# Other order numbers for a two-layer kernel on one core: the quantizer and the second rotary step change places, and fewer waits on shared PSUM banks

## The chip, the cores and the metric

The kernel runs on one core of a Trainium2 chip. The time is the device time of one execution in microseconds (us); several executions are made, and their median is what is compared. The trace is from one more execution of the same program, taken by the hardware profiler.

Engines are called as the profile calls them: PE is TensorE (PEld its weight loads), DVE is VectorE, ACT is ScalarE, POOL is GpSimd, SP is SyncE, which here only issues transfers.

## The reference, cut to what matters

Thirty-two sequences of 512 tokens with 256 features pass through two layers. In outline, with the parts that this case speaks of:

```python
# layer 0, per sequence (x is L0_attn_hidden)
xn = layernorm(x)
x2 = xn + global_latent_attn(rmsnorm(xn))       # 16 heads, causal: q, k -> rotary -> qk-norm -> softmax
s  = x2 + local_gqa_attn(rmsnorm(x2))           # the same with a window of 64 keys
h  = xn @ hadamard                              # "had" in the kernel
q  = clip(round(h / scale), -8, 7) * scale      # scale = max|h| / 7 of each token: the quantizer
x  = x + s * silu(q @ ternary(weight).T)        # "ffn" and the gate
# layer 1, per sequence
z  = layernorm(x)
u  = z @ B ; hs = scan(lam, u)                  # complex linear recurrence: u0 and u1, scans
s  = real(hs @ C) + z * D_skip                  # out0 and out1
x  = x + s * silu(moe(z))                       # 8 experts, one for each token, with a capacity
```

The first part of the kernel goes as far as `s` of layer 1 and the router of `moe`, which sends each token's row to a slot of its expert; the experts run over the slots afterwards. `u`, `hs` and `B`, `C` are complex, held as real and imaginary parts; the scan works on values that are turned by `cosT` and `sinT`, so that it is real.

## The kernel before, in words

**Two parts.** The first part, `pipeline`, takes the 32 sequences through everything up to the router in *turns*: one turn does each stage of a sequence once, with the stages of four neighbouring sequences laid over each other (FRONT works two sequences ahead, GATE and GLOBAL one, BETWEEN and LOCAL are at the current one, ENDING, BACK and RECUR one behind). Twenty-eight of these turns are a loop of 14 iterations with two turns each; the turns before and after it are written out. The second part runs the experts and is the same in both kernels.

**What orders a turn.** Each engine gets its own list of instructions. The stages are generators that yield a *tick*, and `weave` sorts their pieces by it. Attention gives the beat: one step of a head group and a key block each few ticks, global attention first, local attention behind it. The side work gets its tick from two tables: `PLAN` for PE, `WHEN` for all other engines. PE's side uses (a projection `p0_0`, a transpose `xT0`, an output `o0_1`, `had0`, `u1_0`, `out0`, ...) also get a PSUM bank from `PLAN`: sorted by tick, they take banks 0, 1 and 4 of `work` in turn. A use may start when the use before it on the same bank has been copied away, which the semaphore counts `taken` tell; `bank`, `taken_at` and `free_at` work this out from the table. So a number in `PLAN` moves a piece of PE's work, and by that also says whose copy it waits for.

**The lines that the steps speak of** (numbers of the kernel before):

- PE: L882 scores, L909 probabilities times values, L917 transposes of the weighted sums, L824 transposes (xT, yT, zT, and a0/a1 of the attention output), L834 all projections (p, had, ffn, o, out), L991 the recurrence inputs u0 and u1, L852 and L863 transposes of k and q, L966 transposes of the quantized values.
- ACT: L1153 exponentials of the scores; L1101 and L1102 logarithm and exponential of a reciprocal root, for the statistics of a layernorm (`sc<-mv`) or the qk-norm (`nrm`); L1185 copy of half of xT; L1138 and L1139 the high parts of q.
- DVE: L1494 to L1499 the quantizer's scale and products for a half of h (a reduction over 512 elements, two steps on 128x2 elements at L1496 and L1497, two products that copy PSUM away), L1506 and L1507 its rounding over 1024 elements; L1394 to L1410 sums, products and scaling for rotary and qk-norm, L1416 and L1417 the low parts of q and k; L1637 to L1655 the recurrence (four products that copy u out of PSUM, a turn, two scans, four products); L1447 and L1449 division by the softmax sum; L1459 copies of the transposed attention output; L1464 residual sums; L1481 copies of transposes; L1426 and L1433 copies of transposed k and q.
- POOL: L680 the two rotary products (`rope_half`), L715 and L722 causal and window masks on the probabilities, L734 the skip product, L744 scatters of rows to the slots, L757 and L758 half of the products behind the scan (`u_hid`).

The quantizer, rotary and recurrence work of FRONT and RECUR falls at the passage from global to local attention, ticks 30 to 50.

Of the kernel before, what the change touches and what calls it, by code (L numbers as in the profile page):

```python
# [154 lines left out]
class Chain:  # L155
# [21 lines left out]
    (ENDING, {"a1_0": 9, "a1_1": 6, "o1_0": 11, "o1_1": 14}),  # L177
    (GLOBAL, {"a0_0": 42, "a0_1": 40, "o0_0": 43, "o0_1": 45}),
    (BETWEEN, {"yT0": 0, "yT1": 4, "p1_0": 2, "p1_1": 5, "p1_2": 8, "p1_3": 10, "k1": 23, "q1_0": 24, "q1_1": 26, "q1_2": 26, "q1_3": 28}),
    (GATE, {"ffn0": 10, "ffn1": 13}),  # L180
    (BACK, {"zT0": 22, "zT1": 21, "logit": 23, "count": 24}),
    (RECUR, {"u0_0": 24, "u0_1": 24, "u1_0": 37, "u1_1": 36, "out0": 51, "out1": 57}),
    (FRONT, {"xT0": 11, "xT1": 12, "p0_0": 20, "p0_1": 22, "p0_2": 25, "p0_3": 30, "had0": 30, "had1": 30, "k0": 46, "q0_0": 49, "q0_1": 49, "q0_2": 49, "q0_3": 52, "qT": 39}),
# [13 lines left out]
}  # L197
# [1599 lines left out]
```

## Time and profile before

| | us |
|---|---|
| three runs | 5168.84, 5161.93, 5164.05 (median 5164.05) |
| the profiled execution: time | 5171.58 |
| its span from first to last instruction | 5169.8 |
| PE busy | 4281.0 (83%) |
| DVE busy | 3140.9 (61%) |
| ACT busy | 2334.1 (45%) |
| POOL busy | 2294.5 (44%) |

The loop of 28 turns lies between 361 and 3702 us of the span; the two turns in the rows further down are one that begins near 2534 and ends near 2653. Busy shares are means over two parts with different limits, so they say little of a turn; what an engine waits for inside one says more.

### The profile page before, as it was taken

To read this page: it belongs to the slowest core of one execution; us is meant where nothing else is said; L and a number is where in the kernel's file an instruction comes from. 1 tells how busy PE (TensorE), PEld (TensorE's weight loads), DVE (VectorE), ACT (ScalarE), POOL (GpSimd) and SP (SyncE) were. 2 spreads that over 40 slices of the span, in tenths; PEclk is the share of its full clock that TensorE was granted. 3 is DMA by queue.
4 is the path that set the end of the run, shared out by engine and by line. 5 is a ranking of instruction groups with operands and counts; after the bars stand their busy time and mean duration, and the time that the engine had idled before them with its cause. 6 is when DMAs were issued, how large, how long until landed. Compare 5 with 4: busy or idle time off the path is not lost. (4 is left out here: it accounts for less than half of the span.)

```text
span 5169.8 us, 82599 instructions
## 1 busy us (share of the span) xinstructions
PE 4281.0 (83%) x25352; PEld 2470.2 (48%) x25352; DVE 3140.9 (61%) x5652; ACT 2334.1 (45%) x5098; POOL 2294.5 (44%) x2578
## 2 busy tenths in 40 slices
PE   4788887878787887888787887888876999999997
PEld 2444444444444444444444444444444666666665
DVE  4567676767666666767676766667663344343433
ACT  3555554445455454545444444545531333333333
POOL 1344444444444444444444444444452555555454
PEclk8898898888898898888888888889877999999999
DMA  9100000000000000000000000000002444444443
GB/s 289 56 21 26 26 22 22 26 22 22 22 25 27 22 22 22 30 22 24 24 22 22 21 22 30 22 22 22 26 21 74 142 121 133 122 116 131 119 123 81
DMA packets 238035, 279.64 MB, mean 54 GB/s; under 512 B 33549, under 2 KB 216911, under 8 KB 237520
## 3 DMA queue, kind: packets, MB, share of 16 engines
q1 hardware_dynamic: 202192, 197.48, 12.7%
q0 software_dynamic: 35328, 75.89, 5.5%
q8 instruction: 251, 4.11, 0.3%
q14 instruction: 264, 2.16, 0.1%
HBM read 167.43 MB, written 126.75 MB: 57 GB/s over the span
## 5 line engine op out<-in xcount | busy, mean ns | idle before, releaser
L1153 ACT ACTIVATE probs_all<-score 128x384 f32<-128x384 f32 (+2 forms) x2560 | 1127.2, 504 | 1343.4 <-PE score L882 1341.6
L715 POOL TENSOR_SCALAR_AFFINE_SELECT probs_all<-probs_all 128x512 f32<-128x512 f32 x1024 | 763.0, 745 | 1967.2 <-ACT probs_all L1153 1963.5
L909 PE MATMUL work<-probs_all,v_sb 128*32 128x192 f32 (+4 forms) x8192 | 705.4, 414 | 105.0 <-issue 94.4
L882 PE MATMUL score<-qT,kT 64*128 64x384 f16 (+2 forms) x2560 | 558.8, 366 | 214.6 <-ACT probs_all L1153 208.4
L882 PEld LDWEIGHTS score<-qT,kT 64*128 64x128 f16 x2560 | 152.9, 94 | 709.1 <-ACT probs_all L1153 438.8
L991 PE MATMUL work<-zT,bT 128*128 128x512 f32 x512 | 294.5, 728 | 142.1 <-DVE xT L1499 140.7
L722 POOL TENSOR_SCALAR_AFFINE_SELECT probs_all<-probs_all 128x512 f32<-128x512 f32 (+1 forms) x512 | 344.0, 672 | 66.2
L909 PEld LDWEIGHTS work<-probs_all,v_sb 128*32 128x32 f32 x8192 | 170.7, 113 | 332.4 <-issue 271.0
L834 PE MATMUL work<-wo,attnT 128*128 128x256 f32 x1024 | 287.2, 430 | 14.5 <-ACT xT L1185 12.8
L1068 PE MATMUL work<-ropetmps,probs_all 128*128 128x256 f32 x1280 | 281.4, 380 | 5.2 <-DVE probs_all L1742 2.9
L1068 PE MATMUL work<-qx,probs_all 128*128 128x256 f32 x1280 | 281.4, 380 | 4.8 <-DVE probs_all L1742 2.9
L1447 DVE RECIPROCAL rden<-work 128x16 f32<-128x16 f32 x256 | 63.7, 249 | 357.7 <-PE work L917 357.7
L1268 ACT ACTIVATE probs_all<-score 128x512 f32<-128x512 f32 x160 | 95.6, 597 | 391.8 <-PE score L1057 391.8
L1068 PEld LDWEIGHTS work<-ropetmps,probs_all 128*128 128x128 f32 x1280 | 241.5, 190 | 44.0 <-issue 11.9
L1068 PEld LDWEIGHTS work<-qx,probs_all 128*128 128x128 f32 x1280 | 241.6, 190 | 43.6 <-issue 11.6
L834 PEld LDWEIGHTS work<-wo,attnT 128*128 128x128 f32 x1024 | 210.6, 216 | 78.1 <-issue 24.3
L991 PEld LDWEIGHTS work<-zT,bT 128*128 128x128 f32 x512 | 115.4, 238 | 277.1 <-DVE xT L1499 147.8
L863 PE MATMUL work<-ident_h,qx 128*128 128x128 f16 x2048 | 168.1, 231 | 92.9 <-DVE x L1464 50.5
L1742 DVE TENSOR_SCALAR probs_all<-score 128x512 f32<-128x512 f32 x80 | 55.4, 692 | 305.5 <-PE score L1057 305.5
L680 POOL TENSOR_TENSOR ropetmps<-qk,rope 128x640 f32<-128x640 f32 x128 | 199.0, 1579 | 93.4 <-ACT v_sb L1118 80.5
L834 PE MATMUL work<-wqkv,xT 128*128 128x384 f32 x512 | 234.3, 589 | 2.5 <-ACT v_sb L1118 1.6
L834 PE MATMUL work<-wqkv,yT 128*128 128x384 f32 x512 | 222.0, 560 | 1.5 <-DVE attnT L1459 0.9
(261 smaller groups left out, 8519.3 us busy)
## 6 DMA issues: line engine op xcount, KB each, us to landing
slots<-zeros SPq DMA_DIRECT2D x72, 520.0 KB, 9.6
x_in<-in_x SPq DMA_DIRECT2D x32, 512.0 KB, 4.3
x<-in_x SPq DMA_DIRECT2D x32, 512.0 KB, 3.8
kept_x<-x SPq DMA_DIRECT2D x32, 512.0 KB, 2.9
kept_s<-s_out SPq DMA_DIRECT2D x32, 512.0 KB, 3.0
xn<-slots SPq DMA_DIRECT2D x20, 520.0 KB, 4.0
qk<-slots SPq DMA_DIRECT2D x20, 520.0 KB, 4.1
qT<-in_W SPq DMA_DIRECT2D x8, 1024.0 KB, 6.7
```

The costliest lines, as they stand in the source:

```text
L680: ins = pool.tensor_tensor(ropetmp[2 + j][:, :, :].rearrange("p t (h d) -> p t h d", h=H + KVH), pairs[:, :, :, :, part], table, ALU.mult)
L715: tri = pool.affine_select(out=pr[:, :, 0:P], in_=pr[:, :, 0:P], compare_op=ALU.is_ge, fill=0.0, base=0, pattern=[[0, GH], [1, P]], channe ...
L722: tri = pool.affine_select(out=pr[:, :, WIN:w], in_=pr[:, :, WIN:w], compare_op=ALU.is_ge, fill=0.0, base=-1, pattern=[[0, GH], [-1, n]], ...
L834: last = mm(w[:, j * n:(j + 1) * n], lhs[k](t), rhs[k], start=(k == 0), stop=(k == len(lhs) - 1))
L863: last = pe.transpose(w[:, j * P:(j + 1) * P], qx[:, t, 2 * pair_:2 * pair_ + 2].rearrange("p h d -> p (h d)"), ident_h[:, :])
L882: mm(score[c % 3][:, 0:heads * w].rearrange("p (h w) -> p h w", h=heads), kT[kind][rows_, kb, g // 2, :], qT[kind][rows_, at:at + heads, k ...
L909: last = mm(bank(name)[32 * j:32 * j + 32, kb * P:kb * P + w], v_sb[2 if kind else b][:, kb, 2 * (g // 2) + j % 2, :], pr[:, j, :], start= ...
L991: last = mm(w[:, :], bT[c][:, k, h * P:(h + 1) * P], zT[:, k, :], start=(k == 0), stop=(k == KT - 1))
L1068: last = mm(opsum[m][:, (t % 2) * D:(t % 2 + 1) * D], hidden[:, f, t * P:(t + 1) * P], w2[b][:, f, :], start=(f == 0), stop=(f == FT - 1))
L1153: f(pr[:, h0:h0 + 2 * heads - 1:2, :], score[chunk % 3][:, 0:heads * w].rearrange("p (h w) -> p h w", h=heads), ACT.Exp, scale=HD ** -0.5) ...
L1268: f(hidden[:, g, :], ring[g % 4][:, :], ACT.Relu).then_inc(relu_a.sem, 1)
L1447: chained(chain, v.reciprocal(rden[g % 2][:, :, :], w[:, :, :, HD]))
```

## The change

All numbers of `PLAN` and `WHEN` are from a new choice of orders, and a helper `wait_taken` replaces loops over several semaphores: of several uses on one PSUM bank, PE (and ACT) waits only for the last, and leaves out a wait that the first use's own wait for its bank already covers. The instructions that compute are the same ones, in number and shape, in both kernels. The core of the diff (the numbers in one table line and one `WHEN` line as examples; the orders further down show what they come to):

```diff
-    (RECUR, {"u0_0": 24, "u0_1": 24, "u1_0": 37, "u1_1": 36, "out0": 51, "out1": 57}),
+    (RECUR, {"u0_0": 23, "u0_1": 23, "u1_0": 37, "u1_1": 37, "out0": 53, "out1": 58}),
...
-    "had0": 34, "had1": 34, "round": 36, "qT": 40, "k0": 47, "q0_0": 49, "q0_1": 49, "q0_2": 49, "q0_3": 55, "k1": 24,
+    "had0": 33, "had1": 35, "round": 38, "qT": 41, "k0": 48, "q0_0": 51, "q0_1": 51, "q0_2": 52, "q0_3": 58, "k1": 22,
...
+        def wait_taken(eng, s, *names, then=None):
+
+            for name in names:
+                if then is not None and place(then) == place(name) and not later(name, then, s):
+                    continue
+                if not any(place(o) == place(name) and before(name, o, s) for o in names):
+                    eng.wait_ge(taken(name), taken_at(name, s))
+
+        def before(name, other, s):
+
+            if isinstance(s, int):
+                return taken_at(name, s) < taken_at(other, s)
+            return taken_at(name, NSEQ // 2) < taken_at(other, NSEQ // 2)
+
+        def later(name, then, s):
+
+            if isinstance(s, int):
+                return not used(then, s) or taken_at(name, s) > free_at(then, s)
+            return taken_at(name, NSEQ // 2) > free_at(then, NSEQ // 2)
...
-                for n in (2, 3):
-                    name = f"q{kind}_{n}"
-                    pe.wait_ge(taken(name), taken_at(name, s))
+                wait_taken(pe, s, *[f"q{kind}_{n}" for n in (2, 3)])
...
-                        for k in range(KT):
-                            pe.wait_ge(taken(f"a{kind}_{k}"), taken_at(f"a{kind}_{k}", s))
+                        wait_taken(pe, s, *[f"a{kind}_{k}" for k in range(KT)], then=f"o{kind}_0")
```

The other loops of that kind (in `project`, `between`, `back`, `recur` on PE, in `gating` and `between` on ACT) are replaced in the same way. In the loop's body PE has 20 semaphore instructions that only wait where it had 28, and 305 register instructions where it had 310; ACT has 257 register instructions where it had 259. SP's order of transfers is the same. In the changed file the lines of PE and POOL that are named above stand 10 to 20 lines lower, those of DVE 11 lines lower.

The first place is DVE at the passage from global to local attention, here before: behind the products of the quantizer's second half (L1499).

```order
L1499 TENSOR_SCALAR xT<-work,sc 128x256 x2
L1394 TENSOR_REDUCE nrm<-rot 128x80
L1400 TENSOR_TENSOR ropetmps<-qk,rope 128x640 x2
...
L1404 TENSOR_TENSOR rot<-ropetmps 128x80x8
L1406 TENSOR_TENSOR rot<-ropetmps 128x80x8
...
L1506 TENSOR_SCALAR xT<-xT 128x1024
...
L1507 TENSOR_SCALAR q_int<-xT 128x1024
L1410 TENSOR_TENSOR rot<-rot,nrm 128x1280
...
L1637 TENSOR_TENSOR tmp<-work,cosT 128x512
...
L1642 TENSOR_TENSOR tmp<-work,sinT 128x512
```

And the same place of the changed kernel, with its own line numbers (L1510 is the L1499 of before, L1648 is L1637, L1517 is L1506):

```order
L1510 TENSOR_SCALAR xT<-work,sc 128x256 x2
...
L1648 TENSOR_TENSOR tmp<-work,cosT 128x512
...
L1653 TENSOR_TENSOR tmp<-work,sinT 128x512
L1517 TENSOR_SCALAR xT<-xT 128x1024
...
L1518 TENSOR_SCALAR q_int<-xT 128x1024
L1458 RECIPROCAL rden<-work 128x16
...
L1405 TENSOR_REDUCE nrm<-rot 128x80
L1411 TENSOR_TENSOR ropetmps<-qk,rope 128x640 x2
...
L1417 TENSOR_TENSOR rot<-ropetmps 128x80x8
...
L1470 COPY attnT<-work 128x512
```

The products of u1, the rounding and the division by the softmax sum now stand ahead of the rotary sums; the scaling L1410 has moved behind both copies of attnT, and L1416 and L1417 behind the last product of the recurrence (L1655).

The second place is POOL's row in the same stretch, before: behind the second pair of scatters.

```order
L744 DMA slots<-xn,idx 36864x260 x2
...
L680 TENSOR_TENSOR ropetmps<-qk,rope 128x640 x2
...
L722 AFFINE_SELECT probs_all<-probs_all 128x4x128
...
L757 TENSOR_TENSOR first_half<-tmp 128x512
L758 TENSOR_TENSOR first_half<-tmp 128x512
```

And in the changed kernel (L764 is the scatter, L700 the rotary pair, L735 and L742 the masks, L777 and L778 the u_hid products):

```order
L764 DMA slots<-xn,idx 36864x260 x2
...
L742 AFFINE_SELECT probs_all<-probs_all 128x4x128
...
L777 TENSOR_TENSOR first_half<-tmp 128x512
L778 TENSOR_TENSOR first_half<-tmp 128x512
...
L735 AFFINE_SELECT probs_all<-probs_all 128x4x128
...
L742 AFFINE_SELECT probs_all<-probs_all 128x4x128
...
L700 TENSOR_TENSOR ropetmps<-qk,rope 128x640 x2
```

The rotary pair now comes behind the first two pairs of masks and the u_hid products.

The third place is PE with the numbers of the banks, from `p0_3` (the first `wqkv0` row) over had0 and had1 to u1, before:

```order
L834 MATMUL work0<-wqkv0,xT 128x384 x2
L834 MATMUL work1<-had,xT 128x256 x4
...
L834 MATMUL work4<-had,xT 128x256 x4
...
L991 MATMUL work4<-zT,bT0 128x512 x2
...
L991 MATMUL work1<-zT,bT1 128x512 x2
```

And in the changed kernel, where L854 is L834 and L1006 is L991:

```order
L854 MATMUL work1<-wqkv0,xT 128x384 x2
L854 MATMUL work4<-had,xT 128x256 x4
L854 MATMUL work0<-had,xT 128x256 x4
...
L1006 MATMUL work1<-zT,bT0 128x512 x2
L1006 MATMUL work4<-zT,bT1 128x512 x2
```

The first half of u1 now uses the bank of `p0_3` and the second that of had0, where before they used the banks of had1 and had0. Further on in PE's row the transposes of k and the first three of q, which stood one or more attention steps ahead of `out0`, stand directly ahead of its step, and at the start of a turn the transposes xT stand behind the second half of the local output (`o1_1`) and two more steps of scores.

## Rows read from the trace of the kernel before

**Rows 1.** Busy time of each engine in the loop of 28 turns.

```profile
core 0: us, PE busy (x) PEld busy (x) DVE busy (x) ACT busy (x) POOL busy (x), PEclk, DMA share, GB/s
361.00:3702.00 3341.00, 2702.56 (x18574) 1473.20 (x18568) 2322.46 (x4230) 1686.58 (x3955) 1474.38 (x1711) 0.88 0.08 24
```

**Rows 2.** Waits in the loop: engine line, waited for, total us, times, longest.

```profile
PE score L882 <- ACT probs_all L1153: 185.7, 140, 3.6
PE work L991 <- DVE xT L1499: 135.5, 28, 5.2
PE work L824 <- DVE attn L1449: 89.5, 28, 3.2
```

**Rows 3.** Timeline of DVE in one turn: start, length, line, [idle before <-releaser].

```profile
2581.91 3.35 DVE L1496 TENSOR_SCALAR sc<-sc 128x2 f32<-128x2 f32 x1
2585.30 0.17 DVE L1497 RECIPROCAL sc<-sc 128x2 f32<-128x2 f32 x1
2587.01 0.82 DVE L1496 TENSOR_SCALAR sc<-sc 128x2 f32<-128x2 f32 x1
2592.58 1.25 DVE L1406 TENSOR_TENSOR rot<-ropetmps 128x640 f32<-128x640 f32 x1
2593.86 1.01 DVE L1506 TENSOR_SCALAR xT<-xT 128x1024 f32<-128x1024 f32 x1
2595.52 1.48 DVE L1410 TENSOR_TENSOR rot<-rot,nrm 128x1280 f32<-128x1280 f32 x1
2601.40 0.69 DVE L1459 COPY attnT<-work 128x512 f32<-128x512 f32 x1 [0.79 <-PE work L824]
2602.25 0.69 DVE L1459 COPY attnT<-work 128x512 f32<-128x512 f32 x1 [0.16 <-PE work L824]
```

**Rows 4.** Timeline of POOL in the same stretch.

```profile
2582.13 3.10 POOL L680 TENSOR_TENSOR ropetmps<-qk,rope 128x640 f32<-128x640 f32 x2
2585.95 0.64 POOL L722 TENSOR_SCALAR_AFFINE_SELECT probs_all<-probs_all 128x512 f32<-128x512 f32 x1
2586.55 1.26 POOL L757 TENSOR_TENSOR first_half<-tmp 128x512 f32<-128x512 f32 x1
```

**Rows 5.** The group of DVE's L1496 in the loop: xcount | busy us, mean ns.

```profile
L1496 DVE TENSOR_SCALAR sc<-sc 128x2 f32<-128x2 f32 x56 | 118.1, 2108 | 1.9
```

**Rows 6.** Timeline of PE from u1 to out0 in the same turn.

```profile
2589.00 5.49 PE L991 MATMUL work<-zT,bT 128*128 128x512 f32 x8 [5.18 <-DVE xT L1499]
2613.89 1.22 PE L863 MATMUL work<-ident_h,qx 128*128 128x128 f16 x16 [1.55 <-DVE x L1464]
2615.95 0.69 PE L834 MATMUL work<-cT,first_half 128*128 128x256 f32 x2
...
2619.60 0.34 PE L882 MATMUL score<-qT,kT 64*128 64x384 f16 x2
2619.86 0.43 PE L909 MATMUL work<-probs_all,v_sb 128*32 128x128 f32 x8
```

**Rows 7.** Timelines at the start of the turn: DVE, then ACT, then PE.

```profile
2537.22 0.69 DVE L1481 COPY xT<-work 128x512 f32<-128x512 f32 x1 [1.73 <-PE work L824]
...
2549.30 0.30 ACT L1101 ACTIVATE sc<-mv,eps 128x4 f32<-128x4 f32 x1 [2.76 <-DVE mv L1383]
...
2550.34 1.37 PE L882 MATMUL score<-qT,kT 64*128 64x384 f16 x3 [3.61 <-ACT probs_all L1153]
```

**Rows 8.** Timeline of DVE behind attnT, up to out0.

```profile
2602.86 1.22 DVE L1416 TENSOR_TENSOR qx<-rot,qx 128x1024 f16<-128x1024 f32 x1
2604.77 1.12 DVE L1645 TENSOR_TENSOR tmp<-tmp 128x512 f32<-128x512 f32 x1
2612.55 0.68 DVE L1655 TENSOR_TENSOR tmp<-tmp,cosT 128x512 f32<-128x512 f32 x1
2614.35 1.87 DVE L1433 COPY qT<-work 128x512 f32<-128x512 f32 x3
2619.70 0.69 DVE L1661 TENSOR_TENSOR s_out<-work,s_out 128x512 f32<-128x512 f32 x1 [2.86 <-PE work L834]
```

More of the change, by code:

```diff
@@ L176 @@
 PLAN = [
-    (ENDING, {"a1_0": 9, "a1_1": 6, "o1_0": 11, "o1_1": 14}),
-    (GLOBAL, {"a0_0": 42, "a0_1": 40, "o0_0": 43, "o0_1": 45}),
-    (BETWEEN, {"yT0": 0, "yT1": 4, "p1_0": 2, "p1_1": 5, "p1_2": 8, "p1_3": 10, "k1": 23, "q1_0": 24, "q1_1": 26, "q1_2": 26, "q1_3": 28}),
+    (ENDING, {"a1_0": 9, "a1_1": 6, "o1_0": 11, "o1_1": 13}),
+    (GLOBAL, {"a0_0": 42, "a0_1": 42, "o0_0": 43, "o0_1": 45}),
+    (BETWEEN, {"yT0": 0, "yT1": 4, "p1_0": 3, "p1_1": 5, "p1_2": 8, "p1_3": 10, "k1": 23, "q1_0": 24, "q1_1": 26, "q1_2": 26, "q1_3": 28}),
     (GATE, {"ffn0": 10, "ffn1": 13}),
-    (BACK, {"zT0": 22, "zT1": 21, "logit": 23, "count": 24}),
-    (RECUR, {"u0_0": 24, "u0_1": 24, "u1_0": 37, "u1_1": 36, "out0": 51, "out1": 57}),
-    (FRONT, {"xT0": 11, "xT1": 12, "p0_0": 20, "p0_1": 22, "p0_2": 25, "p0_3": 30, "had0": 30, "had1": 30, "k0": 46, "q0_0": 49, "q0_1": 49, "q0_2": 49, "q0_3": 52, "qT": 39}),
+    (BACK, {"zT0": 21, "zT1": 19, "logit": 23, "count": 24}),
+    (RECUR, {"u0_0": 23, "u0_1": 23, "u1_0": 37, "u1_1": 37, "out0": 53, "out1": 58}),
+    (FRONT, {"xT0": 16, "xT1": 15, "p0_0": 20, "p0_1": 22, "p0_2": 25, "p0_3": 30, "had0": 31, "had1": 31, "k0": 50, "q0_0": 51, "q0_1": 51, "q0_2": 51, "q0_3": 54, "qT": 38}),
 ]
@@ L946, in project @@
                     if t == 0:
-                        for k in range(KT):
-                            pe.wait_ge(taken(f"{x}{k}"), taken_at(f"{x}{k}", s))
+                        wait_taken(pe, s, *[f"{x}{k}" for k in range(KT)], then=f"p{kind}_0")
                     token_major(s, f"p{kind}_{t}", tiles(buf), [wqkv[kind][:, k, :] for k in range(KT)], [t], NQKV)
@@ L977, in between @@
                 yield TICK["yT0"]
-                for n in range(2):
-                    pe.wait_ge(taken(f"o0_{n}"), taken_at(f"o0_{n}", s))
+                wait_taken(pe, s, *[f"o0_{n}" for n in range(2)], then="yT0")
                 transposes(s, lambda t, k: x2[b][:, t, k * P:(k + 1) * P], ["yT0", "yT1"])
@@ L999, in back @@
                 yield TICK["logit"]
-                for k in range(KT):
-                    pe.wait_ge(taken(f"zT{k}"), taken_at(f"zT{k}", s))
+                wait_taken(pe, s, *[f"zT{k}" for k in range(KT)], then="logit")
                 token_major(s, "logit", tiles(zT), [wr[:, k, :] for k in range(KT)], range(T), E)
@@ L1018, in recur @@
                 yield TICK["u0_0"]
-                for k in range(KT):
-                    pe.wait_ge(taken(f"zT{k}"), taken_at(f"zT{k}", s))
+                wait_taken(pe, s, *[f"zT{k}" for k in range(KT)], then="u0_0")
                 recurrence_inputs(s, 0)
@@ L1191, in gating @@
                 ag.start(s)
-                for n in range(2):
-                    act.wait_ge(taken(f"ffn{n}"), taken_at(f"ffn{n}", s))
+                wait_taken(act, s, *[f"ffn{n}" for n in range(2)])
                 f(gtmp[1][:, :, :], gtmp[0][:, :, :], ACT.Exp, scale=-1.0).then_inc(exp_y.sem, 1)
@@ L1203, in between @@
                 am.start(s)
-                for n in range(2):
-                    act.wait_ge(taken(f"o0_{n}"), taken_at(f"o0_{n}", s))
+                wait_taken(act, s, *[f"o0_{n}" for n in range(2)])
                 act.wait_ge(qkx_ready[0].sem, rounds(s, 1))
```

16 rows, old and new, of the table WHEN are left out of this document.

## The prediction

> **What bounds the kernel now.** First the table by stretch [rows 1]: the loop's 28 turns take 3341 us, 119.3 us each, and PE is busy for 2702.56 of them, 96.5 us per turn. No engine is full, so the remaining 22.8 us of a turn are waits, and these have to be read one by one. The list of waits [rows 2] says whom PE waits for: 185.7 us for exponentials, 135.5 us for the quantizer's copy of had1 (28 times, so 4.8 us in each turn), 89.5 us for the divided attention output (3.2 per turn). A turn is therefore a relay: in one stretch DVE holds PE up, in another PE holds DVE up, and only what is taken from the runner of the moment counts.
>
> The timelines show who runs when. From about 2559 to 2616 DVE has almost no gap: the quantizer, the rotary sums, the rounding and the scaling follow one another [rows 3], and PE stands before u1 for 5.18 us and before the transposes of k and q for 1.55 [rows 6]. Behind out0, which begins at 2615.95, the roles are turned: DVE waits 2.86 us for it before its sum [rows 8], and up to the next turn's output PE is the runner. At a turn's start DVE is late again: ACT waits 2.76 us for the layernorm's statistics, and PE then 3.61 us for ACT [rows 7]. So the change is worth what it takes from DVE's row before out0 and at the turn's start, less what it puts there. I call T0 the end of DVE's last attnT copy, 2602.25 + 0.69 = 2602.94 [rows 3], and count first how much earlier it comes, then what follows it.
>
> **The held quantizer.** On 128x2 elements L1497 takes 0.17 us, but L1496, on the same 128x2, took 3.35 and 0.82 [rows 3], and over the loop 2108 ns in the mean, 118.1 us in all [rows 5]. Arithmetic on two columns can't explain that. POOL's row does: the rotary pair L680 runs from 2582.13 to 2585.23, and L1496 from 2581.91 to 2585.26; the second L1496 ends at 2587.83 and L757 at 2587.81 [rows 3, 4]. So a small DVE step was held while POOL's products ran. Free of that, both would take 2 x 0.17, and 3.35 + 0.82 - 0.34 = 3.83 us per turn would be gone. The rotary pair does move away, behind two pairs of masks and the u_hid products. These now lie beside the quantizer instead: masks of 0.64 and products of 1.26 us [rows 4]. The nearest row for such a neighbour is the second L1496 itself, 0.65 above its 0.17; for the two steps I leave 0.95 in (bounds 0 and 3.0, the second if the place of the long hold is taken by two masks and both products). Gain **2.9** (0.8 to 3.8).
>
> **The rotary pair's new place.** By the new order it starts some 5 us later, which is where the rounding L1506 and L1507 now stands. I expect it to hold the first of them for its remainder. L1506 alternated with masks so far and took 1.01 [rows 3]; with the pair's 3.10 [rows 4] beside it the bounds are 0 and 3.1, and I take 0.8, since most of the pair should be over when u1's four products, which read PSUM, are done. Cost **0.8**. The rotary sums (L1400 to L1406) come later and meet more masks: L1406 took 1.25 in this turn [rows 3]; a hold of 0.4 for each of three instructions is 1.2 where I take 0.8 to stand now. Cost **0.4** (-0.4 to 1.2).
>
> **The scaling and the output's transposes.** L1410 moves behind attnT: 1.48 us less the overlap of starts, **1.4** in T0's favour [rows 3]. The division by the softmax sum moves ahead of the rotary sums, so PE transposes the attention output while DVE does those 5 us of work, and the waits of 0.79 and 0.16 before attnT [rows 3] go: **0.95**. PE's own waits for L1449 and L1499 [rows 2] go too, but they lie beside DVE's busy stretch and are not counted a second time. The new banks have u1 wait for p0_3 and had0, which are copied earlier than had1; what covers this edit is DVE's row, and if DVE were not the runner it would be worth up to the 5.18 [rows 6].
>
> **The start of the turn.** DVE's copy of xT and its wait of 1.73 for PE [rows 7] move behind the layernorm's statistics. The copy itself, some 0.7, and up to 0.9 of the wait are free then, but ACT's half of xT is now copied between the statistics and the exponentials on which PE waits, about 0.6. I take **0.4** (0 to 1.6).
>
> T0's sum: 2.9 - 0.8 - 0.4 + 1.4 + 0.95 + 0.4 = 4.45 us earlier.
>
> **From T0 to out0.** Before, out0 began 2615.95 - 2602.94 = 13.0 us behind T0. In the new order L1410 (1.4) comes into this stretch, L1416 and L1417 (1.9 together, 2602.86 to 2604.77, rows 8) move to its end, and then come, one behind the other, k's transposes, the residual sum, kT, the first qT, and out0. Adding DVE's starts in the new order puts the end of L1417 at 11.8 behind T0, and the round trip to out0 takes about as long as from L1655's start to L1433's first copy and out0 now (2612.55 to 2615.95, 3.4): 15.2. That is 2.2 later; but a step of two scores (0.34) and a weighted sum (0.43) [rows 6], 0.77 us, now lies ahead of out0 instead of behind it, for PE has to do them anyway. Cost **1.4** (0.7 to 3).
>
> **The waits left out.** Eight semaphore instructions of an iteration on PE and a few register instructions. No row prices them. The nearest is the shortest wait shown, 0.16 [rows 3]; four such a turn bound it by 0 and 0.6, and since PE stands at most of these places for another's data anyway, I take **0.1**.
>
> Sum per turn: 4.45 - 1.4 + 0.1 = 3.15 us. The 28 turns of the loop count in full, the four others lie partly in stretches where stages are missing and count as two: 30 x 3.15 = 94.5 us. From the profiled execution's 5171.58 that is 5077; the profiled execution lies 7.5 above the median of 5164.05, from which the same gain gives **5070**. The experts' part is untouched.
>
> **A rule that weighs against this.** The Trainium skill (SBUF — State Buffer, "Who interferes with whom") says that whoever issues first gets the pair of ports that VectorE and GpSimd share, for the whole instruction, and that the other blocks. The trace agrees that one blocks for the other's whole length, but not on who comes first: L1496 started 0.22 us ahead of L680 and was still held past both of its products [rows 3, 4].
>
> **The rivals.** (a) *The hold only moves.* The rotary pair meets the rounding at its start, and L1506 is held for the full 3.1 instead of 0.8. For it: the pair's place and the rounding's differ by less than the pair's length, by the order. Against it: u1's four products lie between. Then 3.15 - 2.3 = 0.85 per turn, 26 us: 5138. Chance 0.18.
>
> (b) *First come is not held.* A step that starts ahead of POOL keeps its time, so that L1506 isn't held by the pair (0.8 less) and the quantizer's small steps, which come to a POOL that works on masks, lose nothing (0.95 less), and with L1410 moved POOL's masks run free, so that the exponentials' consumers come earlier too. Then 3.15 + 1.75 = 4.9 per turn, 147 us: 5017. This is what the rule above would make of it. Against it speaks the pair of rows named there. Chance 0.12.
>
> (c) *Slower: out0 falls behind a relay of copies.* out0 now stands behind k, three of q and their banks: each of three handovers (residual sum to q, kT to q, qT to out0) may cost a wait like today's 1.55 [rows 6], so that the stretch costs 1.4 + 3 x 1.55 = 6.05 instead of 1.4. It decides against the change from the point where these waits take more than T0's 4.45 (beyond two of them); at three the turn is 1.5 us longer, 45 us in all: 5209. For it: PE then has nothing to put between but two scores and a weighted sum (0.77 us), and DVE waits for out0 already. Against it: kT's and qT's copies take 0.6 each and the same three handovers stand before out0 today, with one wait among them. Chance 0.13.
>
> (d) *No change.* T0 is earlier, but exponentials or sums from PE hold the freed stretch, since PE waits more for ACT (185.7) than for any one of the others [rows 2]. About 5164. Chance 0.10.
>
> **How the numbers follow.** My forecast has 0.47, the rivals 0.18, 0.12, 0.13 and 0.10. Two executions of this kernel differ by about 0.2%, 10 us, which is what a measurement can tell. Faster by more than that hold the forecast, (a) and (b), 0.77; within it (d), 0.10; slower (c), 0.13. The range leaves out (c) and the far end of (b): 5005 to 5165. The likeliest case's own range, with the bounds of hold and out0 set against each other, is 5040 to 5105.
>
> **What would show it.** In the changed profile L1496 should fall from 118.1 us to under 40, the PE wait for L1499 to under 30, that for L1449 to near nothing, and a turn from 119.3 to about 116.2. L1506 (1.01 now) should show the pair's remainder, at 1.5 to 2 us; at 3 or more, (a) is true. A new wait before out0 or the transposes of q, of more than 3 us per turn, means (c). The prediction is wrong if DVE's row gets shorter as said but PE's waits for exponentials grow by as much.

## The result: faster by 2.8%, more than forecast, and where it came from

| | before | changed |
|---|---|---|
| median, us | 5164.76 (4 runs) | 5016.74 (4 runs, 5014.40 to 5026.47) |
| ratio, 95% interval | | 0.9716 (0.9700 to 0.9733) |
| span of the profiled execution, us | 5169.8 | 5024.6 |
| busy in it: PE, DVE, ACT, POOL, us | 4281.0, 3140.9, 2334.1, 2294.5 | 4253.0, 3057.2, 2319.8, 2275.9 |

The kernel is 148 us faster; 94 were forecast. The time lies in the stated range of 5005 to 5165, but 23 us below the 5040 to 5105 that the prediction gave for its likeliest case: the size of the gain was underestimated by a third. The loop's 28 turns give most of it: 3225 us where they took 3341 [rows 1]. Those borders are rounded; from the first loop branch to the last, 26 turns, a turn takes 115.16 us in the mean instead of 119.47. That is 4.31 per turn, or 121 us in 28 turns; the other 24 us of the profiled spans lie outside the loop. Medians here and below are of fast runs: one execution each of pair_small (12568 us), u1_bank (12528 us) and div_back (5399 us), at a lower granted clock, is left out.

The windows view of the changed kernel, its loop (columns as in [rows 1]):

```profile
338.00:3563.00 3225.00, 2703.21 (x18628) 1476.45 (x18627) 2242.68 (x4233) 1674.03 (x3959) 1460.96 (x1719) 0.90 0.08 25
```

PE's work is the same (2703.21 us busy, 2702.56 before), so the 116 us are waits of PE that are gone. DVE is busy for 80 us less, although it executes the same instructions: these are holds that are gone. Some waits of the changed kernel's loop, PE's alone (line, waited for, total us, times, longest):

```profile
PE score L900 <- ACT probs_all L1166: 191.7, 146, 4.3
PE work L854 <- DVE attnT L1470: 95.5, 28, 3.7
...
PE work L1006 <- DVE xT L1510: 52.4, 28, 1.9
PE work L982 <- DVE q_int L1518: 50.9, 28, 5.1
...
PE work L854 <- POOL tmp L778: 8.4, 14, 0.6
```

Against [rows 2]: the wait for the quantizer's copy fell from 135.5 to 52.4 us, and that for the divided attention output (89.5) is gone; PE now stands one step later, before the output projection, for the copy of attnT (95.5), and for the rounding (50.9). The wait for exponentials is as large as before.

The DVE timeline of one turn of the changed kernel, at the place of [rows 3]; its line numbers are 11 higher:

```profile
2485.96 1.53 DVE L1666 TENSOR_TENSOR tmp<-tmp,cosT 128x512 f32<-128x512 f32 x1
...
2488.12 1.12 DVE L1507 TENSOR_SCALAR sc<-sc 128x2 f32<-128x2 f32 x1
2489.27 0.17 DVE L1508 RECIPROCAL sc<-sc 128x2 f32<-128x2 f32 x1
...
2490.98 0.17 DVE L1507 TENSOR_SCALAR sc<-sc 128x2 f32<-128x2 f32 x1
...
2492.18 0.68 DVE L1648 TENSOR_TENSOR tmp<-work,cosT 128x512 f32<-128x512 f32 x1
...
2493.97 0.68 DVE L1653 TENSOR_TENSOR tmp<-work,sinT 128x512 f32<-128x512 f32 x1
2494.57 0.84 DVE L1517 TENSOR_SCALAR xT<-xT 128x1024 f32<-128x1024 f32 x1
2495.44 1.00 DVE L1518 TENSOR_SCALAR q_int<-xT 128x1024 bf16<-128x1024 f32 x1
...
2500.70 1.25 DVE L1417 TENSOR_TENSOR rot<-ropetmps 128x640 f32<-128x640 f32 x1
...
2502.68 1.28 DVE L1470 COPY attnT<-work 128x512 f32<-128x512 f32 x2
```

And POOL in the same stretch:

```profile
2487.95 1.26 POOL L777 TENSOR_TENSOR first_half<-tmp 128x512 f32<-128x512 f32 x1
2489.17 1.26 POOL L778 TENSOR_TENSOR first_half<-tmp 128x512 f32<-128x512 f32 x1
...
2491.75 3.10 POOL L700 TENSOR_TENSOR ropetmps<-qk,rope 128x640 f32<-128x640 f32 x2
```

L1507 (L1496 before) takes 1.12 and 0.17 us where it took 3.35 and 0.82, and the copies of attnT wait for nothing. What is left of the hold, 0.95 us, ends with POOL's first u_hid product (2489.24 and 2489.21). The rotary pair, 2491.75 to 2494.85, lies almost exactly beside the four products of u1 (2492.18 to 2494.65), which keep their 0.68 us: one of their inputs comes from PSUM. So the pair holds nothing for long; the rounding's L1517, which begins 0.28 us before the pair ends, takes 0.84, and 0.68 in its shortest turn. The Trainium skill (SBUF — State Buffer, "Who interferes with whom") states that a VectorE instruction with at most one SBUF input, outside the two-port modes, does not contend with GpSimd; the trace agrees (0.68 us beside the pair and without it).

By the median over twenty turns, the end of the last attnT copy stands 5.18 us earlier behind the quantizer's start (16.57 instead of 21.75), and the first sum of out0 4.05 us earlier (34.40 instead of 38.45). A hold has come up ahead of that start: L1666, the last product of the first half of the recurrence, takes 1.53 there beside masks, where L1655 took 0.68 in the kernel before (medians of 28 turns).

### The profile page after: what moved, and what is told of

It is laid out like the page before. It is cut to its first block and busy times, and to the rows that moved or that the text cites. A ratio compares the mean times of both kernels' runs of the same rounds, so it can differ in the third digit from the quotient of the medians.

```text
span 5024.6 us, 82259 instructions
## 1 busy us (share of the span) xinstructions
PE 4253.0 (85%) x25352; PEld 2460.1 (49%) x25352; DVE 3057.2 (61%) x5652; ACT 2319.8 (46%) x5098; POOL 2275.9 (45%) x2578
## 5 line engine op out<-in xcount | busy, mean ns | idle before, releaser
L1166 ACT ACTIVATE probs_all<-score 128x384 f32<-128x384 f32 (+2 forms) x2560 | 1112.1, 503 | 1088.8 <-PE score L900 1086.6
L735 POOL TENSOR_SCALAR_AFFINE_SELECT probs_all<-probs_all 128x512 f32<-128x512 f32 x1024 | 728.8, 712 | 1875.8 <-ACT probs_all L1166 1817.1
L927 PE MATMUL work<-probs_all,v_sb 128*32 128x192 f32 (+4 forms) x8192 | 685.3, 404 | 115.0 <-issue 92.6
L900 PE MATMUL score<-qT,kT 64*128 64x384 f16 (+2 forms) x2560 | 573.5, 364 | 221.4 <-ACT probs_all L1166 213.6
L854 PE MATMUL work<-wo,attnT 128*128 128x256 f32 x1024 | 303.4, 449 | 107.6 <-DVE attnT L1470 107.6
L742 POOL TENSOR_SCALAR_AFFINE_SELECT probs_all<-probs_all 128x512 f32<-128x512 f32 (+1 forms) x512 | 345.8, 675 | 66.2
L1006 PE MATMUL work<-zT,bT 128*128 128x512 f32 x512 | 276.5, 678 | 54.7 <-DVE xT L1510 54.3
L854 PEld LDWEIGHTS work<-wo,attnT 128*128 128x128 f32 x1024 | 217.5, 223 | 166.6 <-issue 121.0
L1279 ACT ACTIVATE probs_all<-score 128x512 f32<-128x512 f32 x160 | 95.5, 597 | 391.9 <-PE score L1070 391.9
L700 POOL TENSOR_TENSOR ropetmps<-qk,rope 128x640 f32<-128x640 f32 x128 | 199.8, 1583 | 90.2 <-ACT v_sb L1131 77.9
L854 PE MATMUL work<-wqkv,xT 128*128 128x384 f32 x512 | 237.0, 595 | 0.9 <-DVE xT L1492 0.9
L854 PE MATMUL work<-wqkv,yT 128*128 128x384 f32 x512 | 224.3, 566 | 1.5 <-DVE attnT L1470 0.9
L1070 PE MATMUL score<-xT,qT 128*128 128x512 f32 x480 | 215.4, 599 | 3.9 <-DVE xT L1678 3.9
L1070 PE MATMUL score<-zT,qT 128*128 128x512 f32 x480 | 212.9, 593 | 3.7 <-DVE zT L1678 2.9
```

The source lines that it names most:

```text
L700: ins = pool.tensor_tensor(ropetmp[2 + j][:, :, :].rearrange("p t (h d) -> p t h d", h=H + KVH), pairs[:, :, :, :, part], table, ALU.mult)
L735: tri = pool.affine_select(out=pr[:, :, 0:P], in_=pr[:, :, 0:P], compare_op=ALU.is_ge, fill=0.0, base=0, pattern=[[0, GH], [1, P]], channe ...
L742: tri = pool.affine_select(out=pr[:, :, WIN:w], in_=pr[:, :, WIN:w], compare_op=ALU.is_ge, fill=0.0, base=-1, pattern=[[0, GH], [-1, n]], ...
L854: last = mm(w[:, j * n:(j + 1) * n], lhs[k](t), rhs[k], start=(k == 0), stop=(k == len(lhs) - 1))
L900: mm(score[c % 3][:, 0:heads * w].rearrange("p (h w) -> p h w", h=heads), kT[kind][rows_, kb, g // 2, :], qT[kind][rows_, at:at + heads, k ...
L927: last = mm(bank(name)[32 * j:32 * j + 32, kb * P:kb * P + w], v_sb[2 if kind else b][:, kb, 2 * (g // 2) + j % 2, :], pr[:, j, :], start= ...
```

## The experiments

Each kernel was timed against the kernel before on the same chip. Per turn, PE's busy time and its idle time inside the loop were taken from each trace between loop branches. These columns are of one execution each: before and waits_only, whose times are the same, differ by 0.51 us per turn and by 0.36 in PE's busy time, so differences of that size say nothing.

| kernel | median us | ratio to before (95%) | us per turn | PE busy | PE idle |
|---|---|---|---|---|---|
| before | 5164.8 | 1 | 119.47 | 96.51 | 22.96 |
| changed | 5016.7 | 0.9716 (0.9700 to 0.9733) | 115.16 | 96.33 | 18.83 |
| waits_only | 5165.0 | 0.9996 (0.9988 to 1.0005) | 118.96 | 96.15 | 22.80 |
| rope_only | 5175.1 | 1.0015 (1.0006 to 1.0023) | 119.99 | 97.37 | 22.62 |
| pair_small | 5111.1 | 0.9901 (0.9884 to 0.9919) | 117.51 | 96.30 | 21.21 |
| rope_back | 5110.7 | 0.9904 (0.9888 to 0.9919) | 118.10 | 96.88 | 21.22 |
| u1_behind | 5082.0 | 0.9838 (0.9825 to 0.9851) | 116.94 | 97.47 | 19.47 |
| u1_bank | 5194.4 | 1.0052 (1.0038 to 1.0065) | 121.03 | 98.34 | 22.69 |
| scaled_back | 5103.6 | 0.9878 (0.9863 to 0.9894) | 117.57 | 97.03 | 20.53 |
| div_back | 5114.6 | 0.9901 (0.9886 to 0.9917) | 118.23 | 97.76 | 20.47 |
| k_group_back | 5130.3 | 0.9928 (0.9915 to 0.9942) | 118.16 | 96.63 | 21.53 |
| xT_back | 5049.0 | 0.9775 (0.9761 to 0.9788) | 116.11 | 96.70 | 19.41 |
| u0_back | 5045.8 | 0.9771 (0.9757 to 0.9784) | 115.43 | 95.34 | 20.09 |
| skip_early | 5013.9 | 0.9705 (0.9692 to 0.9719) | 114.40 | 95.28 | 19.12 |

What a kernel loses is told against the changed kernel's 5016.7. Of long lines of the tables the diffs show only the numbers that change.

### The waits alone: waits_only

The changed kernel's code, with all numbers of `PLAN` and `WHEN` as before (one line of them):

```diff
-    (RECUR, {"u0_0": 23, "u0_1": 23, "u1_0": 37, "u1_1": 37, "out0": 53, "out1": 58}),
+    (RECUR, {"u0_0": 24, "u0_1": 24, "u1_0": 37, "u1_1": 36, "out0": 51, "out1": 57}),
```

> Only the helper that leaves waits out is taken over; all order numbers are those of before. Theory (the gain is in the orders): within 0.2% of before, 5155 to 5170 us, since PE stands at these places for data. Rival (the waits were a cost of their own on PE): at least 1 us in each of 30 turns, so 5135 or less.

Measured: 0.9996, with 98 instructions fewer in the trace, 70 of them semaphore instructions of PE. No difference that can be measured: the interval allows a gain of some 6 us at most. With the new orders the same helper leaves out more, 112 of PE's semaphore instructions in the changed kernel; what these are worth there was not measured by itself.

### POOL's pair alone: rope_only, and what it cost: pair_small

The kernel before, with one number changed:

```diff
-"rope_half0": 31,
+"rope_half0": 34,
```

> The kernel before with one number changed: POOL's rotary pair behind the u_hid products and two pairs of masks. Theory (DVE's new order is needed as well): the small steps fall to below 1.5 us together, but DVE then waits some 2 to 3 us for the pair before the rotary differences, since these follow the quantizer at once; 0 to 1.5 us per turn remain, 5120 to 5165. Rival (freeing the quantizer alone makes the gain): 3 us per turn, about 5075.

Measured: 0.15% slower, at 5175 above the 5165 at which the theory ended. The DVE timeline of this kernel, one turn:

```profile
2598.17 0.17 DVE L1496 TENSOR_SCALAR sc<-sc 128x2 f32<-128x2 f32 x1
...
2600.08 0.96 DVE L1496 TENSOR_SCALAR sc<-sc 128x2 f32<-128x2 f32 x1
...
2603.46 2.93 DVE L1400 TENSOR_TENSOR ropetmps<-qk,rope 128x640 f32<-128x640 f32 x2
2606.43 2.08 DVE L1404 TENSOR_TENSOR rot<-ropetmps 128x640 f32<-128x640 f32 x1
```

and its POOL:

```profile
2603.56 4.26 POOL L680 TENSOR_TENSOR ropetmps<-qk,rope 128x640 f32<-128x640 f32 x2
```

The quantizer is free (0.17 and 0.96), and the hold is found again on the rotary steps: L1400's two take 2.93 where they took 1.55, L1404 2.08 where it took 0.82, 2.64 together; POOL's pair itself is stretched from 3.10 to 4.26. No wait of DVE for the pair appears, as my theory had it: the two simply hold each other up in another place. So the gain needs a place for the pair, not just its removal from the quantizer.

What the pair costs in its old place was measured by making it small: POOL's products of two of the twenty heads, those of the other eighteen left out.

```diff
...
+                    hs = H + KVH if kind else 2
...
-                        pairs[:, :, :, :, part], table, ALU.mult)
+                        pairs[:, :, 0:hs, :, part], table[:, :, 0:hs, :], ALU.mult)
```

> The kernel before with GpSimd's two rotary products of global attention cut to 2 of 20 heads, so that their output is not the reference's; everything else, the order too, is that of before. It gives what these 3.1 us cost in their old place. Theory (they hold VectorE where it is the runner): both small steps at 0.2 to 0.9 us, 2.5 to 4 us per turn less, 5045 to 5090. Rival (VectorE's time there is covered by others, so that the gain of the changed kernel comes from elsewhere): above 5130.

Measured: 0.9901, 51 us, 1.96 per turn: less than the theory's 2.5 to 4, more than the rival's. (The profiled execution lies 9 us below the median, that of before 7 above, so the two profiles differ by more than the medians.) Both small steps fell (0.22 and 0.24), 3.7 us of DVE's time. In the median turn some 2.4 of it reach the end of attnT, since the rotary steps now lie beside masks, and some 1.2 the first sum of out0. The timeline of PE in this kernel shows a part of the reason (the first rows of out0):

```profile
2568.49 1.22 PE L836 MATMUL work<-cT,first_half 128*128 128x256 f32 x2
2569.50 1.06 PE L836 MATMUL work<-cT,tmp 128*128 128x256 f32 x2
2570.35 0.70 PE L836 MATMUL work<-cT,first_half 128*128 128x256 f32 x2
```

The first two groups run at about half speed (1.22 and 1.06; the same pair of groups later in the row and before takes 0.70 and 0.59). The granted clock from 2568.40 to 2570.50 was 0.50, the lower of its two levels, 1.2 GHz; behind it, to 2572.00, it was 0.98. PE had waited 2.15 us for DVE's residual sum just ahead, up to 2566.08. So about a microsecond of what DVE gave is lost to the clock at this place; over the whole turn PE's busy time, 96.30, is not above that of before.

### Putting the pair back: rope_back, and taking away its cover: u1_behind, u1_bank

The changed kernel, one number:

```diff
-"rope_half0": 34,
+"rope_half0": 31,
```

> The changed kernel with one number put back: POOL's rotary pair directly behind the scatters, ahead of the masks, as before. Theory (the quantizer's small steps are held by the pair, and this was the largest term): the first small step goes back from 1.12 to about 3.3 us, the turn loses 2 to 4 us and the time goes up by 60 to 115 us, to 5075 to 5130. Rival (DVE's new order alone gives the gain, the hold is hidden elsewhere): at most 30 us, up to 5045.

Measured: 5110.7, 94 us lost. The size is as expected, but the held instruction is another one: the quantizer's first small step stays at 1.11. The DVE timeline of this kernel:

```profile
2544.37 0.69 DVE L1665 TENSOR_TENSOR tmp<-tmp,sinT 128x512 f32<-128x512 f32 x1
2544.97 4.58 DVE L1666 TENSOR_TENSOR tmp<-tmp,cosT 128x512 f32<-128x512 f32 x1
...
2550.19 1.11 DVE L1507 TENSOR_SCALAR sc<-sc 128x2 f32<-128x2 f32 x1
```

and POOL:

```profile
2545.31 3.10 POOL L700 TENSOR_TENSOR ropetmps<-qk,rope 128x640 f32<-128x640 f32 x2
2548.36 0.63 POOL L735 TENSOR_SCALAR_AFFINE_SELECT probs_all<-probs_all 128x512 f32<-128x512 f32 x1
```

In the new order the scatters come earlier against the quantizer, so that the pair meets L1666, the last product of the first half of the recurrence. It takes 4.58 us instead of 0.69, and so in each of the loop's turns, though it began 0.34 us ahead of the pair, and it was held past both products and a mask.

On `u1_behind` VectorE's products of u1 come behind the rounding:

```diff
-"u1_0": 38, "u1_sum": 42,
+"u1_0": 39, "u1_sum": 42,
```

> The changed kernel with one number moved: on VectorE the products of u1 come behind the rounding and the division, so that the rounding and not these products lies beside POOL's rotary pair. Theory (products that read PSUM run beside the pair at full speed, and so cover it; the rounding would be held): the rounding's first step goes from 0.84 to 2 to 3.5 us, the turn loses 0.5 to 2.5 us, 5030 to 5090. Rival (the hold depends on who starts first or on something else, not on this cover): both rounding steps stay below 1.1 us and the time within 10 us of the changed kernel, 5007 to 5027.

Measured: 5082.0, 65 us lost, inside the expected span. The rounding's first step takes 1.57, less than the 2 to 3.5 us expected; the second takes 1.95. DVE, one turn:

```profile
2529.64 1.57 DVE L1517 TENSOR_SCALAR xT<-xT 128x1024 f32<-128x1024 f32 x1
2531.25 1.95 DVE L1518 TENSOR_SCALAR q_int<-xT 128x1024 bf16<-128x1024 f32 x1
...
2533.74 0.68 DVE L1648 TENSOR_TENSOR tmp<-work,cosT 128x512 f32<-128x512 f32 x1
```

and POOL:

```profile
2529.09 3.55 POOL L700 TENSOR_TENSOR ropetmps<-qk,rope 128x640 f32<-128x640 f32 x2
```

The rounding's two steps are held by 1.68 us together against the changed kernel. Here L1517, which came 0.55 behind the pair's start, got in between its two products (the pair is stretched to 3.55); it was not held past both.

On `u1_bank` the first half of u1 uses the bank of had1:

```diff
+BANK_OF["u1_0"] = 0
 BANK_USES = [[(n, off) for n, off in SIDE + SUMS if BANK_OF[n] == b] for b in range(5)]
```

> The changed kernel with the first half of u1 on the PSUM bank of had1 instead of that of p0_3, so that its products on PE again wait for the copy of had1. Theory (u1's products on VectorE are the cover over GpSimd's rotary pair, and they need u1 early): VectorE waits 1.5 to 3 us for u1 behind the quantizer, or the pair meets the rounding; 5055 to 5110. Rival (the banks don't matter since VectorE is the runner, as the prediction counted it): within 10 us of 5017.

Measured: 5194.4, 178 us lost, slower than the kernel before and beyond the expected span. DVE, one turn (lines one higher than in the changed kernel):

```profile
2600.01 0.88 DVE L1511 TENSOR_SCALAR xT<-work,sc 128x256 f32<-128x256 f32 x2
2604.76 0.69 DVE L1649 TENSOR_TENSOR tmp<-work,cosT 128x512 f32<-128x512 f32 x1 [3.87 <-PE work L1007]
...
2607.67 0.69 DVE L1653 TENSOR_TENSOR tmp<-work,cosT 128x512 f32<-128x512 f32 x1 [1.62 <-PE work L1007]
```

DVE, which until then is never idle in this stretch, waits 3.87 and 1.62 us for u1 behind the quantizer. The clock adds to it: PE is busy for 98.34 us per turn with the work that takes 96.33 in the changed kernel, at a mean granted clock of 0.87 in the loop instead of 0.89. So the other bank, which the prediction counted at nothing, is what lets u1's products stand where they cover the pair. (The edit also adds 588 instructions of the engines' sequencers, registers and semaphores, to the trace; their share was not separated.)

### The scaling, the division, the transposes of k: scaled_back, div_back, k_group_back

```diff
-"scaled0": 43,
+"scaled0": 40,
```

> The changed kernel with one number put back: VectorE's scaling L1421 (L1410 of before) ahead of the copies of attnT, as before, instead of behind them. Theory (DVE is the runner up to attnT, and the scaling is worth its 1.4 us there, while behind attnT it costs as much unless something covers it): the time lies 0 to 40 us above the changed kernel; with out0 bound by the low part of k on DVE the scaling must be done before out0 in either case, so I expect the lower half, 5017 to 5037. Rival (the output's chain o0 is the path): the full 1.4 us per turn, 5050 to 5065.

Measured: 5103.6, 87 us lost; my theory's 0 to 20 is refuted, and the rival's 1.4 per turn is exceeded too. DVE, one turn:

```profile
2556.87 1.80 DVE L1421 TENSOR_TENSOR rot<-rot,nrm 128x1280 f32<-128x1280 f32 x1
...
2561.70 1.23 DVE L1659 TENSOR_TENSOR_SCAN tmp<-lam,tmp 128x512 f32<-128x512 f32 x1
2564.41 0.69 DVE L1475 TENSOR_TENSOR x<-work,xn 128x512 f32<-128x512 f32 x1 [1.49 <-PE work L854]
```

Ahead of attnT the scaling takes 1.80 us from PE, which waits there; behind the first scan DVE then has nothing to do for 1.49 us while PE makes o0_0. In the changed kernel the scaling fills just that hole. So the step was worth 1.6 us and cost nothing behind attnT; of the other 0.8 us per turn 0.7 is PE's busy time, 97.03 instead of 96.33, not much above what two executions differ by.

```diff
-"r3": 7,
+"r3": 8,
```

> The changed kernel with one number moved: the division by the softmax sum behind the rotary differences instead of ahead of the rotary sums. Theory (PE's transposes of the attention output then stand open before the copies of attnT again): waits of about 0.95 us per turn or somewhat more on VectorE, as before, 5035 to 5065. Rival (PE has slack there): within 10 us of 5017.

Measured: 5114.6, 98 us lost, over twice the expected. The waits of before are back on DVE:

```profile
2566.61 0.69 DVE L1470 COPY attnT<-work 128x512 f32<-128x512 f32 x1 [0.78 <-PE work L844]
2567.47 0.69 DVE L1470 COPY attnT<-work 128x512 f32<-128x512 f32 x1 [0.16 <-PE work L844]
...
2570.85 1.85 DVE L1421 TENSOR_TENSOR rot<-rot,nrm 128x1280 f32<-128x1280 f32 x1
```

That is the 0.95 of the prediction. The rest: rotary steps and the scaling are held by masks (L1421 1.85 instead of 1.47), and PE's busy time rises by 1.4 us per turn, the largest such rise but u1_bank's.

In `k_group_back` the scaling, the high and low parts of q and k, and the transposes of k and q stand ahead of the scans' products again, and out0 one to two ticks earlier:

```diff
-"k0": 50, "q0_0": 51, "q0_1": 51, "q0_2": 51,
+"k0": 46, "q0_0": 49, "q0_1": 49, "q0_2": 49,
...
-"scaled0": 43, "hi0": 42, "low0": 45, "out0": 53
+"scaled0": 40, "hi0": 39, "low0": 43, "out0": 51
```

> The changed kernel with the scaling, the high and low parts of q and k and the transposes of k and q put back to about the places of before, ahead of the first scan's products. Theory by the prediction's terms (1.4 us won ahead of attnT, 1.4 lost between attnT and out0): within 15 us of the changed kernel, 5002 to 5032. Rival (out0 behind the transposes is the price that is left, about 1.1 us by the two traces, and the scaling is free): 5017 less up to 33, 4984 to 5002. Other side (ScalarE's high parts stand ahead of exponentials and hold PE): above 5032.

Measured: 5130.3, 114 us lost; both the theory and the rival miss, and the time is that of the other side. If the scaling's 87 us simply add, the rest of the edit costs about 27. DVE waits 1.67 us for o0_0 as in scaled_back (median of twenty turns); ScalarE's share, the other side's mechanism, was not separated.

### The turn's start, u0, and the skip product: xT_back, u0_back, skip_early

```diff
-"xT0": 16, "xT1": 15, "o1_1": 13
+"xT0": 11, "xT1": 12, "o1_1": 14
...
-"xT0": 17, "xT1": 16,
+"xT0": 13, "xT1": 11,
```

> The changed kernel with the transposes xT and their copies put back to the start of the turn as before, ahead of the second half of the local output. Theory (the term of 0.4 us per turn, bounds 0 and 1.6): 5015 to 5065, about 5029. Rival (the turn's start carries a larger part of what the prediction missed): above 5065.

Measured: 5049.0, 32 us lost, 0.95 per turn in the loop. Inside the theory's span, at more than twice its value.

```diff
-"u0_0": 23, "u0_1": 23
+"u0_0": 24, "u0_1": 24
...
-"u0_0": 24,
+"u0_0": 25,
```

> The changed kernel with the inputs u0 of the recurrence put back behind the token count on PE, and their products behind the count on VectorE, as before. Theory (this edit is worth at most 1 us per turn, since the two traces lose 1.6 us before the count and win 0.4 behind it): 4995 to 5045. Rival (u0 ahead of the count is a main part of the gain that the prediction did not count, over 1 us per turn): above 5045.

Measured: 5045.8, 29 us lost, 0.8 above the theory's upper end and so, by the time, in the rival's span. By the mechanism it is not: the loop loses 0.27 us per turn, 8 us in all, where the rival wanted over 1 per turn. Some 10 us more lie in the head and the tail of the profiled span, 5.2 of them a stall of PE in the first turn; the rest of the 29 is mostly the 10 us by which the changed kernel's profiled execution lies above its median.

```diff
-"skip": 24,
+"skip": 21,
```

> The changed kernel with one number moved: GpSimd's skip product (2.35 us) two masks earlier, where VectorE waits for PE's transposes of z, instead of beside the token count, where it holds one step of 32 columns for 1.68 us instead of 0.19. Theory (each product of GpSimd costs VectorE its length wherever VectorE computes from SBUF and is the runner, and nothing elsewhere): the step falls to about 0.2 us and the time by 20 to 45 us, to 4972 to 4997. Rival (the token count is not on the path): within 10 us of 5017. Third (the gate's step on VectorE is held instead and ScalarE waits for it): slower.

Measured: 5013.9, an interval that overlaps the changed kernel's. The time is the rival's, not the theory's. The turn is 0.76 us shorter. Its DVE timeline, one turn:

```profile
2577.96 0.18 DVE L1623 TENSOR_TENSOR lg<-lg 128x32 f32<-128x32 f32 x1
...
2597.81 1.94 DVE L1518 TENSOR_SCALAR q_int<-xT 128x1024 bf16<-128x1024 f32 x1
```

The step of the count is free (0.18; 1.67 in the mean of the changed kernel), but DVE comes earlier to the masks, and L1518 is held for 1.94 instead of 1.00. Of the 1.5 us won, 0.94 is paid again there to the same neighbour. The 28 turns would give 21 us, and 3 came. In this profile PE stands 8.4 us in the first turn with nothing that the profile shows as a cause, and in the changed kernel's profile it does not; the rest is again the 10 us of the changed kernel's profiled execution.

## Why the prediction was right or wrong, point by point

**The stretch that bounds.** Right: most of what left DVE's row before attnT (5.18 us) came out of the turn (4.31), and all experiments that put something back there were slower.

**What would show it.** Of the signs named, L1496 came as said (35.9 us, under 40), the wait for L1449 is gone, PE's waits for exponentials grew by 6 us only, and no wait of more than 3 us stands before out0 or the transposes of q. Two missed: PE's wait for the quantizer's copy is 52.4 us, not under 30, and the rounding does not show the pair's remainder.

**The held quantizer, 2.9 us.** Right in size: the second half's products stand 2.89 us earlier (median of twenty turns), and the 0.95 us of hold that were left in are there (1.12 and 0.17, where 0.17 twice is free). In the loop L1496 took 118.1 us; now:

```profile
L1507 DVE TENSOR_SCALAR sc<-sc 128x2 f32<-128x2 f32 x56 | 35.9, 642 | 1.9
```

**The rotary pair's new place, a cost of 0.8.** Mis-sized. L1517 and L1518 take 0.84 and 1.00 where their forms of before took 1.01 and 0.69, 0.14 more together, and a part of that is masks. The sentence "most of the pair should be over when u1's four products, which read PSUM, are done" was the right reason, taken too timidly: nearly all of the pair lies beside them. u1_behind shows 1.68 of hold where they don't cover it. The forecast that L1506 shows 1.5 to 2 us missed.

**The rotary sums, a cost of 0.4.** Missed: their durations are the same as before (0.82 three times and 1.25).

**The scaling 1.4 and the transposes 0.95.** Right on DVE's row: both are in the 5.18 us by which attnT is earlier, where the prediction's terms without the turn's start gave 4.05.

**From T0 to out0, a cost of 1.4.** Mis-sized in its parts. It was 2.2 by which out0 comes later behind T0, less 0.77 for work of PE that no longer lies behind out0. Of the 2.2 only 1.13 came (5.18 less 4.05, by the first sum); the 0.77 shows in no row by itself. The reason given, one chain over DVE's low parts, k and q, was incomplete: POOL's second product behind the scan ends together with it. The timelines of DVE, POOL and PE in the changed kernel:

```profile
2517.22 1.88 DVE L1444 COPY qT<-work 128x512 f32<-128x512 f32 x3
```

```profile
2515.29 1.27 POOL L777 TENSOR_TENSOR tmp<-tmp 128x512 f32<-128x512 f32 x1
2516.51 1.27 POOL L778 TENSOR_TENSOR tmp<-tmp 128x512 f32<-128x512 f32 x1
```

```profile
2515.17 0.62 PE L872 MATMUL work<-ident_h,kx 128*128 128x128 f16 x8 [1.04 <-DVE kx L1428]
...
2517.56 0.43 PE L927 MATMUL work<-probs_all,v_sb 128*32 128x128 f32 x8
2517.96 0.70 PE L854 MATMUL work<-cT,first_half 128*128 128x256 f32 x2
```

And of POOL and PE in the kernel before:

```profile
2614.53 1.28 POOL L758 TENSOR_TENSOR tmp<-tmp 128x512 f32<-128x512 f32 x1
```

```profile
2615.30 0.53 PE L909 MATMUL work<-probs_all,v_sb 128*32 128x192 f32 x8
2615.95 0.69 PE L834 MATMUL work<-cT,first_half 128*128 128x256 f32 x2
```

In the changed kernel POOL's second product ends at 2517.78, the first of the three copies near 2517.9, and out0 begins at 2517.96, as PE ends its weighted sums. In this turn PE did not wait ahead of out0 at all; its last wait was the 1.04 us for the low part of k. In 14 of the loop's 28 turns it waits 0.6 us for POOL's product. In the kernel before POOL's second product ended at 2615.81, PE's own row at 2615.83, and out0 began at 2615.95, while the first qT copy was done at about 2615.0 [rows 8]: POOL may have been the one that released it, but PE came hardly earlier. The relay of copies has not put a longer wait there, so rival (c) is refuted.

**The new banks, nothing.** Mis-sized as a condition: on its own the edit may bring nothing, but without it the order is 178 us slower (u1_bank). "If DVE were not the runner it would be worth up to the 5.18" described the case; behind the quantizer DVE is not the runner any more when u1 is late, and waits 5.5 us.

**The waits left out, 0.1.** No effect that can be measured, by waits_only; 0.1 per turn would be 3 us, which its interval neither shows nor excludes.

**The turn's start, 0.4.** xT_back puts it at 0.95 per turn, inside its bounds, though with all the other edits in place.

**The sum.** 3.15 us per turn was forecast, 4.31 came. From the quantizer's start to the first sum of out0 1.85 was forecast (4.05 less 2.2) and 4.05 came. Of the 2.20 more, 0.66 is the pair's cover, 0.4 the rotary sums, and 1.07 the way to out0. In the rest of the turn some 1.3 was forecast (0.4 at its start, 0.1 for the waits, 0.77 behind out0) and 0.26 came; ahead of the quantizer's start 0.85 is lost on L1666. So misses of both signs offset each other in the total. For the stretches outside the loop two turns were counted, 6 us; the profiles show 24. Some 9 of them are there before the third sequence's quantizer (205.2 us from the span's start instead of 214.0); where the others come from was not followed. PE's stall in the first turn is not among them: neither of the two profiles has it. It stands only in those of scaled_back, k_group_back, u0_back and skip_early (5.5, 3.9, 5.2 and 8.4 us), which were timed in one batch, and what decides about it stays open.

**The rivals.** (a) is refuted: the pair hardly holds the rounding. (b) gave 5017, and 5016.7 was measured, but its mechanism does not hold: "a step that starts ahead of POOL keeps its time" is contradicted by L1666 in rope_back, which began 0.34 us ahead of the pair and was held 3.9 us, and the 0.95 us that it wanted free on the quantizer's small steps are still held. That its number agrees is luck. What it shares with the measurement is that the pair holds almost nothing in its new place; what frees it is the PSUM input, not the order of starting. (d) is refuted: the time that left DVE's row came out of the turn, and the waits for exponentials did not take it.

**A sum of parts.** Seven single undoings (rope_back, u1_behind, u1_bank, scaled_back, div_back, xT_back, u0_back) lose 94, 65, 178, 87, 98, 32 and 29 us, 583 together, where the whole change brings 148. And the one order number that was moved alone in the kernel before, rope_only, brings nothing. The edits are conditions of each other rather than terms; a sum of terms, as the prediction had it, holds only for the order as a whole.

## What to carry to other kernels

A duration that is far above that of the same shape beside it (3.35 us for 128x2, 0.17 in the next row) points to a hold, and the instruction that ends with it on the neighbouring engine to its cause; an experiment that moves or shrinks that instruction then shows it. To free the held instruction is not enough: look for what will lie beside the long neighbour afterwards, and put a piece of work there that reads PSUM, or a hole in which the engine waits anyway. And after each gain of this kind check PE's busy time for the same work: in u1_bank 2.0 us per turn of the loss are there. More idle time does not by itself mean more busy time, though: u1_behind has 19.47 and 97.47 us, the kernel before 22.96 and 96.51.

## What the runs showed of the hardware that was not expected

- A DVE instruction that started 0.34 us ahead of POOL's pair was held past both of its products and a mask (4.58 us for 0.69); one that started 0.55 us into the first product got in between the two (1.57).
- TENSOR_TENSOR with one input in PSUM kept 0.68 to 0.69 us beside POOL's pair in all of the loop's turns, while TENSOR_TENSOR and TENSOR_SCALAR with inputs in SBUF alone were held for up to 3.9 us. Not every instruction of that kind is held: RECIPROCAL on 128x2 in SBUF (L1508) kept its 0.17 us beside POOL's L778 in 28 of 28 turns, right behind a TENSOR_SCALAR of the same shape that took 1.12 beside L777.
- The same matmuls of a turn took PE between 95.28 and 98.34 us in kernels that differ in the order around them; two executions of equal time differ by 0.36 of that. In the loop the mean granted clock was 0.89 in the one and 0.87 in the other.
